# Weighted-value bursts spread over a pass of an attention pipeline, with the steps behind them moved

## The chip, the cores and the metric

The kernel runs on one core of one Trainium2 chip. TensorE (PE in the profile; PEld is its weight load), VectorE (DVE), ScalarE (ACT), GpSimd (POOL) and the queue of SyncE (SP) run side by side, each in its own written order, and wait for each other on semaphores. The metric is device time in microseconds, the median of several runs.

## The reference

There are eight batches of 512 tokens with 128 channels. Layer 0 is a gated linear scan and then a channel mix, layer 1 causal attention and then a channel mix; each part is normed, scaled and shifted by numbers made from a condition, and added back with a gate.

```
h = layernorm(x) * (1 + ca) + sa
x = x + ga * scan_block(h)            # rmsnorm, projection, tanh and sigmoid gates, scan over tokens, projection
h = layernorm(x) * (1 + cb) + sb
x = x + gb * mix(h)                   # r = sigmoid(xr @ Wr.T); k = relu(xk @ Wk.T)^2; r * (k @ Wv.T)
h = layernorm(x) * (1 + ca1) + sa1
q, k, v = split_heads(h @ Wq.T, h @ Wk.T, h @ Wv.T)   # 16 heads of 8 channels
sim = where(causal, q @ k.T / sqrt(8), -max)
e = exp(sim - max(sim))
attn = e / (sum(e) + exp(denom_bias))
x = x + ga1 * ((attn @ v) @ Wo.T + bo)
h = layernorm(x) * (1 + cb1) + sb1
x = x + gb1 * mix1(h)
```

## The kernel before, in words

**The loop.** All of a batch's work is laid out on a line of 200 slots. A pass of the loop has 40 slots (`PERIOD`), and a batch takes five passes (`DEPTH`), so that up to five batches are in flight. In each slot, for each of the five, `stage` issues what stands at position `T` of that batch's line; a constant `T_...` names the position of a step, and `T` modulo 40 is its slot in the pass. Each engine runs through the same slots in the same order, youngest batch first, and issues its own part. No scheduler moves anything: the table of constants is the order. An engine that waits holds up all that stands behind it.

**Attention.** A batch's 16 heads are handled in four groups, each over ten slots (`SLOTS`). First come nine units of row scores (`row_scores`, L822, with a causal mask added by `mask`, L805) of which VectorE takes row maxima (L1139, L1142). The units take turns in two banks, so that a unit's scores wait for the maxima of the unit two before it. GpSimd splits a group's maxima into parts, TensorE turns them (L903), ScalarE copies them (L745), and SyncE sends them into the stacked queries (L339). Then come nine units of column scores (`col_scores`, L840), from which ScalarE makes exponentials (L678), again over two banks. While one group has its column scores, the next ones have their row scores, in the same slots; a group's tenth slot is empty.

**Weighted values.** For each half of the heads (two groups, 20 slots) nine bursts of float32 matmuls (`weigh`, L864; each adds four heads at a time into `pv_bank`) make the weighted values and, in an extra column, the sums. `half_at` tells which slot of the half a position is; before the change the bursts lie in its slots 3 to 11 from `T_PV` = 134, so in positions 137 to 145, and 20 later for the second half: slots 17 to 25 and 37 to 5 of a pass. At `T_TURN` ScalarE copies the finished bank (L751), two slots later TensorE turns the four pieces (L761, into `turn`), one slot after that VectorE divides by the sums (L1151 to L1160). At `T_OC` TensorE turns the divided results (L761, into `end`, for the attention's output projection), at `T_X3` it projects them. `T_V` is the projection to v (L958 and ScalarE's copies, L719).

**Around it.** In other slots of the pass stand the steps of the younger and older batches: in slot 0 the query projection (L948) with ScalarE's copies, in slot 1 the key projection (L952), in slot 6 the scan block's input projection (L923) and three tanh (L690 to L694), in slots 8 to 10 the scan (L1185 to L1197), in slot 13 the scan block's output projection (L767 from `w_out_g`), in slot 14 its sum `x1` (L1202), in slot 21 the turn for the first mix, in slots 26 to 30 that mix, in slots 34 to 38 the second.

**Fill.** `BUSY_FIRST` lists positions of the first batch at which TensorE runs constant matmuls (`busy`, L775), whose result nobody reads.

Of the kernel before, what the change touches and what calls it, by code (L numbers as in the profile page):

```python
# [24 lines left out]
SLOTS = 10  # L25
# [20 lines left out]
          ((2, 128, 384),), ((2, 384, 512), (6, 384, 512)), ((3, 192, 448),), ((3, 448, 512), (5, 320, 512)),  # L46
          ((4, 256, 512),))
NBURST = len(BURSTS)
FIRST_BURST = 3

PERIOD = NG * SLOTS
DEPTH = 5
# [12 lines left out]
T_UZG = 46  # L65
T_SCAN = 48
T_X1 = 53
# [3 lines left out]
T_HC0 = 61  # L71
T_DIFF0 = 62
T_MIX0 = 64
T_R0 = 66
T_K0 = 68
T_KV0 = 70
# [4 lines left out]
T_HC1 = 79  # L81
T_Q = 80
T_K = 81
# [3 lines left out]
T_PART2_K = 85  # L87
T_PART3_Q = 84
T_PART3_K = 86
T_V = 88  # L90
T_STORE_Q = 85
T_STORE_K = 87
T_STACK_Q = 88
# [2 lines left out]
T_ROW = 104  # L96
T_MAX = 114
T_COL = 123
T_PV = 134
T_TURN = 146  # L100
T_LOAD_GB = 164
T_OC = 171
T_X3 = 179
T_LN3 = 181
T_STD3 = 183
# [7 lines left out]
T_KV1 = 197  # L113
T_OUT = 198
assert T_OUT < PERIOD * DEPTH

BUSY_FIRST = {T_UZG: 4, T_X1: 30, T_HC0: 28, T_R0: 20, T_K0: 5, T_KV0: 8, T_HC1: 34, T_Q: 6, T_K: 5, T_ROW: 40}
BUSY_LAST = {T_OC: 7, T_X3: 5, T_HC2: 36, T_R1: 28, T_K1: 5, T_KV1: 10}

def build(nc, x, w_in, w_norm, b_in, w_x, b_x, w_dt, b_dt, w_out, b_out, f0, c0T, wmod0,
# [3 lines left out]
    with ctx:  # L125
# [130 lines left out]
        def floor0(count):  # L256

            return max(count, 0) if isinstance(count, int) else count
# [16 lines left out]
        def group_at(T, start):  # L275

            if 0 <= T - start < PERIOD:
                return (T - start) // SLOTS, (T - start) % SLOTS
            return None, None  # L280

        def half_at(T, start):

            if 0 <= T - start < PERIOD:
                return (T - start) // (2 * SLOTS), (T - start) % (2 * SLOTS)
            return None, None
# [337 lines left out]
        def _(act):  # L624
# [38 lines left out]
            def first_part(n, b):  # L663
                act.wait_ge(s[("q_full", "k_full")[n]], b + 1)
                nc.scalar.activation(qk_part[:, n, 0], qk_full[:, n], ACT.Copy).then_inc(s["part1_done"], 1)  # L665
# [5 lines left out]
            def stage(b, q, T):  # L671
# [38 lines left out]
                elif T == T_K:  # L710
                    act.wait_ge(s["k_ps"], b + 1)
                    nc.scalar.activation(qk_full[:, 1], front[:, :], ACT.Copy).then_inc(s["k_full"], 1)
                    first_part(1, b)
                elif T == T_V:
                    act.wait_ge(s["pv_step"], floor0(2 * NBURST * (b - 1)))
                    act.wait_ge(s["v_ps"], b + 1)
                    for half in range(2):
# [3 lines left out]
                                             ACT.Copy).then_inc(s["v_done"], 1)  # L721
                elif T == T_OC:
                    act.wait_ge(s["oc_ps"], b + 1)
# [16 lines left out]
                if k == 3:  # L740
# [5 lines left out]
                                         ACT.Copy).then_inc(s["max_copied"], 1)  # L746
                h, k = half_at(T, T_TURN)
                if k == 0:
# [8 lines left out]
        def _(pe):  # L757
# [14 lines left out]
            def busy(count, dst):  # L772

                for _ in range(count):
                    pe.matmul(dst[:, P:3 * P], identb[:, :], mask_row[:, :, :].rearrange("p n c -> p (n c)").unsqueeze(1).broadcast_to([P, 2, P]), start=True, stop=True)  # L775
# [79 lines left out]
            def weigh(b, q, h, burst):  # L855

                if burst == 0:
                    pe.wait_ge(s["o_copied"], 2 * b + h)
                pe.wait_ge(s["exp_done"], NU * (NG * b + 2 * h + 1) + min(2 * (burst // 2) + 2, NU))
                for i, lo, hi in BURSTS[burst]:  # L860
                    for j in range(4):
                        unit, c0 = PROB_AT[j % 2, i]
                        c0 -= HP * i
                        mm = pe.matmul(pv_bank[32 * j:32 * (j + 1), lo:hi], v_aug[:, q, i, 4 * h + j, :],  # L864
                                       probs[:, j // 2, unit, c0 + lo:c0 + hi], start=(burst == 0),
                                       stop=(burst == NBURST - 1), skip_group_check=True)
                mm.then_inc(s["pv_step"], 1)
# [10 lines left out]
            def stage(b, q, T):  # L878
                if isinstance(b, int) and b == 0 and T in BUSY_FIRST:
                    busy(BUSY_FIRST[T], pv_bank)  # L880
                if isinstance(b, int) and b == NB - 1 and T in BUSY_LAST:
                    if T == T_OC:
                        pe.wait_ge(s["row_read"], NU * NG * NB)
                    busy(BUSY_LAST[T], row_bank[0])
                g, k = group_at(T, T_ROW)
# [4 lines left out]
                g, k = group_at(T, T_COL)  # L890
# [6 lines left out]
                g, k = group_at(T, T_MAX)  # L897
                if k == 3:
# [2 lines left out]
                    pe.wait_ge(s["max_split"], G + 1)  # L901
                    stand_alone(pe, G)
                    pe.transpose(turn_b[:, 0:P], max_wide[:, :], identb[:, :]).then_inc(s["max_ps"], 1)  # L903
                h, k = half_at(T, T_PV)
                if k is not None and FIRST_BURST <= k < FIRST_BURST + NBURST:
                    weigh(b, q, h, k - FIRST_BURST)
                h, k = half_at(T, T_TURN)
                if k == 2:

# [40 lines left out]
                elif T == T_K:  # L950
                    pe.wait_ge(s["q_full"], b + 1)
                    pe.matmul(front[:, :], wk_sb[:, :], h_ch[1][:, 1:],  # L952
                              start=True, stop=True).then_inc(s["k_ps"], 1)
                elif T == T_V:
                    pe.wait_ge(s["kv1_done"], floor0(b - 2))
# [5 lines left out]
                    mm.then_inc(s["v_ps"], 1)  # L961
                elif T == T_OC:

# [15 lines left out]
                elif T == T_KV1:  # L979
                    pe.wait_ge(s["ksq1_done"], b + 1)  # L980
                    pe.wait_ge(s["wg1_done"], b + 1)
                    by_tile(end, k_sq[1], wv_g1[:, :], "kv1_ps")

            iterations(pe, stage)

        @block.vector
        def _(dve):
# [137 lines left out]
            def stage(b, q, T):  # L1126
# [3 lines left out]
                if k is not None and k < NU:  # L1130
# [13 lines left out]
                    op.then_inc(s["row_read"], 1)  # L1144
                h, k = half_at(T, T_TURN)
                if k == 3:
# [127 lines left out]
```

## Time and profile before

| | |
|---|---|
| device time, median of 3 | 548.37 us (544.43 to 553.51) |
| the profiled execution | 553.03 us, span 551.2 us |
| TensorE busy | 457.8 us (83%) |
| VectorE busy | 385.4 us (70%) |
| ScalarE busy | 286.5 us (52%) |
| GpSimd busy | 233.0 us (42%) |
| mean granted TensorE clock | 0.876 |

The chain that ended last puts 43% on TensorE, 23% on VectorE, 12% on time in which an engine waited for nothing that the profile shows, 11% on GpSimd. Five full passes lie between 147.2 and 431.2 us; slot 6 of the third begins at 269.7 us.

### The profile page before, as it was taken

What the parts mean: (1) busy time and instruction counts of PE and PEld (TensorE: products, weight loads), DVE (VectorE), ACT (ScalarE), POOL (GpSimd) and SP (SyncE); (2) the same over time, 40 slices, a digit from 0 to 9 for tenths busy, and PEclk for the clock granted to TensorE, in tenths of its full rate; (3) what the DMA queues carried; (4) which work ended last, traced back from release to release, by engine and by line L of the source; (5) the groups of instructions that cost most, each with busy time, mean ns of one, the idle gap of its engine ahead of it and who ended that gap; (6) DMA issues with size and microseconds to landing.
All of it is one profiled execution on the core that took longest, in us unless ns stands there. A gap on an engine that the chain in (4) does not pass through costs nothing.

```text
span 551.2 us, 15181 instructions
## 1 busy us (share of the span) xinstructions
PE 457.8 (83%) x6070; PEld 265.2 (48%) x6070; DVE 385.4 (70%) x1061; ACT 286.5 (52%) x523; POOL 233.0 (42%) x366
## 2 busy tenths in 40 slices
PE   7677566878889888898989897989897986889886
PEld 3465343345345544454445544544554553444464
DVE  5664448697788987889687759995888675764222
ACT  1022501756573658456844666567647763564521
POOL 3314635635551666166715573567245403211110
PEclk9799877879886989599968797989689998978799
DMA  5200470271128004700471025401540171000000
GB/s 135 76 20 1 112 113 2 93 115 43 27 89 116 27 2 132 114 29 4 130 108 36 3 74 118 82 4 56 115 62 3 56 146 32 22 9 2 2 25 20
DMA packets 40772, 32.45 MB, mean 59 GB/s; under 512 B 7157, under 2 KB 39414, under 8 KB 40702
## 3 DMA queue, kind: packets, MB, share of 16 engines
q1 hardware_dynamic: 36782, 29.18, 24.8%
q10 hardware_dynamic: 3920, 2.31, 2.1%
q8 instruction: 48, 0.79, 0.6%
q14 instruction: 22, 0.18, 0.1%
HBM read 19.43 MB, written 11.56 MB: 56 GB/s over the span
## 4 chain that ended last, share of the span: by engine, by line
PE 43%; DVE 23%; issue 12%; POOL 11%; ACT 4%; DMA 3%; SPq 3%; POOLq 0%; DVEq 0%; ACTq 0%
PE pv_bank L864 9%; DVE row_max L1139 8%; PE col_bank L840 5%; PE row_bank L822 5%; PE end L767 4%; PE front L767 4%; POOL rstd L472 3%; SPq L339 2%; PE end L876 2%; DMA q_stack<-max_rows 2%; PE front L948 2%; PE front L761 2%; DVE stats L991 2%; DVE x_hat L1006 2%; PE row_bank L805 2%
## 5 line engine op out<-in xcount | busy, mean ns | idle before, releaser
L1139 DVE TENSOR_REDUCE row_max<-row_bank 128x1 f32<-128x384 f32 (+3 forms) x448 | 183.7, 452 | 81.5 <-PE row_bank L805 80.5
L678 ACT ACTIVATE probs<-col_bank 128x512 f32<-128x512 f32 x288 | 167.0, 593 | 114.5 <-PE col_bank L805 113.2
L822 PE MATMUL row_bank<-k_stack,q_stack 48*64 48x512 bf16 (+7 forms) x1024 | 125.3, 325 | 26.6 <-DVE row_max L1139 24.4
L840 PE MATMUL col_bank<-q_stack,k_stack 51*64 51x512 bf16 (+7 forms) x1024 | 125.6, 325 | 14.4 <-DMA q_stack<-max_rows 7.2
L864 PE MATMUL pv_bank<-probs,v_aug 128*32 128x256 f32 (+3 forms) x1536 | 99.1, 357 | 0.0
L822 PEld LDWEIGHTS row_bank<-k_stack,q_stack 48*64 48x64 bf16 x1024 | 41.0, 111 | 110.9 <-DVE row_max L1139 68.5
L805 PE MATMUL row_bank<-mask_row,identb 64*64 64x128 bf16 (+1 forms) x576 | 67.5, 231 | 0.0
L805 PE MATMUL col_bank<-mask_col,identb 64*64 64x128 bf16 (+1 forms) x576 | 67.2, 230 | 0.0
L840 PEld LDWEIGHTS col_bank<-q_stack,k_stack 51*64 51x64 bf16 x1024 | 41.1, 112 | 35.0 <-ACT probs L678 14.4
L864 PEld LDWEIGHTS pv_bank<-probs,v_aug 128*32 128x32 f32 x1536 | 33.4, 112 | 25.8 <-issue 8.5
L472 POOL TENSOR_TENSOR rstd<-var_eps,neg_half 128x4 f32<-128x4 f32 x32 | 35.9, 1122 | 17.4 <-DVE var_eps L1000 15.1
L1006 DVE TENSOR_SCALAR x_hat<-x,mean_var,rstd 128x128 f32<-128x128 f32 x96 | 31.3, 371 | 9.9 <-POOL rstd L472 9.8
L479 POOL TENSOR_TENSOR x_hat<-h_ch 128x512 f32<-128x512 f32 x14 | 14.5, 1035 | 54.3 <-ACT h_ch L647 54.3
L805 PEld LDWEIGHTS row_bank<-mask_row,identb 64*64 64x64 bf16 x576 | 34.9, 118 | 3.4 <-issue 0.4
L805 PEld LDWEIGHTS col_bank<-mask_col,identb 64*64 64x64 bf16 x576 | 35.2, 119 | 0.2
L775 PE MATMUL pv_bank<-mask_row,identb 128*128 128x256 bf16 x228 | 29.9, 291 | 3.9 <-POOL max_wide L459 3.9
L502 POOL CAST max_wide<-row_max 128x16 bf16<-128x16 f32 x32 | 9.4, 295 | 55.8 <-DVE row_max L1142 55.8
L468 POOL TENSOR_SCALAR var_eps<-mean_var 128x4 f32<-128x4 f32 x28 | 6.5, 231 | 59.5 <-DVE mean_var L997 59.5
L647 ACT ACTIVATE h_ch<-front,mod_col 128x512 f32<-128x512 f32 x16 | 12.5, 779 | 33.8 <-PE front L761 33.8
L775 PEld LDWEIGHTS pv_bank<-mask_row,identb 128*128 128x128 bf16 x228 | 23.8, 105 | 10.0 <-POOL max_wide L459 3.9
L486 POOL TENSOR_TENSOR qk_full<-qk_full,qk_part 128x512 f32<-128x512 f32 x16 | 18.5, 1157 | 20.4 <-ACT qk_part L665 20.4
L1142 DVE TENSOR_REDUCE row_max<-row_bank 128x2 f32<-128x512 f32 x32 | 21.9, 685 | 7.0 <-PE row_bank L805 7.0
(161 smaller groups left out, 762.3 us busy)
## 6 DMA issues: line engine op xcount, KB each, us to landing
k_stack<-k_parts SPq DMA_DIRECT2D x14, 384.0 KB, 8.2
q_parts<-qk_part SPq DMA_DIRECT2D x8, 384.0 KB, 2.9
q_stack<-q_parts SPq DMA_DIRECT2D x16, 192.0 KB
k_parts<-qk_part SPq DMA_DIRECT2D x7, 384.0 KB, 2.6
mod<-mod_rows SPq DMA_DIRECT2D x8, 320.0 KB, 3.3
x_in<-in_L_attn_x SPq DMA_DIRECT2D x8, 256.0 KB, 2.8
q_stack<-q_parts SPq DMA_DIRECT2D x16, 128.0 KB
q_stack<-max_rows SPq DMA_DIRECT2D x128, 3.0 KB
```

Of the source, the lines that this page charges most:

```text
L472: nc.gpsimd.tensor_tensor(rstd[n][:, :], var_eps[n][:, :], neg_half[:, :], ALU.pow).then_inc(s[f"ln{n}_rs"], 1)
L486: nc.gpsimd.tensor_tensor(qk_full[:, n], qk_full[:, n], qk_part[:, n, 0], ALU.subtract).then_inc(s["rest_done"], 1)
L678: nc.scalar.activation(probs[:, g % 2, k], col_bank[(g + k) % 2][:, :], ACT.Exp)\
L767: mm = pe.matmul(dst[:, P * t:P * (t + 1)], lhs[:, P * t:P * (t + 1)], rhs, start=True, stop=True)
L775: pe.matmul(dst[:, P:3 * P], identb[:, :], mask_row[:, :, :].rearrange("p n c -> p (n c)").unsqueeze(1).broadcast_to([P, 2, P]), start=Tru ...
L805: mm = pe.matmul(out, identb[rows, rows], m[rows, 0:len(places), :], start=False, stop=True, skip_group_check=True)
L822: pe.matmul(dst[row:row + HP, c0:c0 + size], q_stack[row:row + HALF, q, t, HP * i:HP * (i + 1)], k_stack[row:row + HALF, q, t, 0:size], st ...
L840: pe.matmul(dst[HP - row:2 * HP - row, c0:c0 + size], k_stack[row:row + KB, q, t, HP * i:HP * (i + 1)], q_stack[row:row + KB, q, t, HP * i:L],
L864: mm = pe.matmul(pv_bank[32 * j:32 * (j + 1), lo:hi], v_aug[:, q, i, 4 * h + j, :], probs[:, j // 2, unit, c0 + lo:c0 + hi], start=(burst ...
L1006: nc.vector.tensor_scalar(x_hat[n][:, t], src[:, t], mean_var[n][:, t, 0:1], rstd[n][:, t:t + 1], ALU.subtract, ALU.mult).then_inc(s[f"ln{ ...
L1139: op = nc.vector.tensor_reduce(dst[:, pair, i:i + 1], src[:, c0:c0 + HP * (i + 1)], AX_X, ALU.max)
L1142: op = nc.vector.tensor_reduce(dst[:, :, 3], src[:, :].rearrange("p (n c) -> p n c", n=2), AX_X, ALU.max)
```

## The change

The nine bursts get a constant each (`T_PV0` to `T_PV8`), in 15 slots of each 20: positions 136, 138, 139, 141, 142, 144, 146, 148, 150, which in a pass are slots 16, 18, 19, 21, 22, 24, 26, 28, 30 for the first half and 36, 38, 39, 1, 2, 4, 6, 8, 10 for the second. `T_TURN` goes from 146 to 151 (ScalarE's copy from slots 26 and 6 to 31 and 11, TensorE's turn from 28 and 8 to 33 and 13, VectorE's division from 29 and 9 to 34 and 14), `T_V` from 88 to 91 (slot 8 to 11) and `T_OC` from 171 to 175 (slot 11 to 15). Of the fill, 40 matmuls ahead of the first batch's first row scores (position 104) become 36 ahead of the second batch's turn for the first mix (position 100, just before slot 21).

```diff
--- before.py
+++ after.py
@@ -46,7 +46,6 @@
           ((2, 128, 384),), ((2, 384, 512), (6, 384, 512)), ((3, 192, 448),), ((3, 448, 512), (5, 320, 512)),
           ((4, 256, 512),))
 NBURST = len(BURSTS)
-FIRST_BURST = 3
 
 PERIOD = NG * SLOTS
 DEPTH = 5
@@ -87,7 +86,7 @@
 T_PART2_K = 85
 T_PART3_Q = 84
 T_PART3_K = 86
-T_V = 88
+T_V = 91
 T_STORE_Q = 85
 T_STORE_K = 87
 T_STACK_Q = 88
@@ -96,10 +95,18 @@
 T_ROW = 104
 T_MAX = 114
 T_COL = 123
-T_PV = 134
-T_TURN = 146
+T_PV0 = 136
+T_PV1 = 138
+T_PV2 = 139
+T_PV3 = 141
+T_PV4 = 142
+T_PV5 = 144
+T_PV6 = 146
+T_PV7 = 148
+T_PV8 = 150
+T_TURN = 151
 T_LOAD_GB = 164
-T_OC = 171
+T_OC = 175
 T_X3 = 179
 T_LN3 = 181
 T_STD3 = 183
@@ -113,8 +120,10 @@
 T_KV1 = 197
 T_OUT = 198
 assert T_OUT < PERIOD * DEPTH
-
-BUSY_FIRST = {T_UZG: 4, T_X1: 30, T_HC0: 28, T_R0: 20, T_K0: 5, T_KV0: 8, T_HC1: 34, T_Q: 6, T_K: 5, T_ROW: 40}
+BURST_AT = (T_PV0, T_PV1, T_PV2, T_PV3, T_PV4, T_PV5, T_PV6, T_PV7, T_PV8)
+assert list(BURST_AT) == sorted(BURST_AT) and T_PV8 < T_TURN < T_PV0 + 2 * SLOTS
+
+BUSY_FIRST = {T_UZG: 4, T_X1: 30, T_HC0: 28, T_R0: 20, T_K0: 5, T_KV0: 8, T_HC1: 34, T_Q: 6, T_K: 5, T_HC0 + PERIOD - 1: 36}
 BUSY_LAST = {T_OC: 7, T_X3: 5, T_HC2: 36, T_R1: 28, T_K1: 5, T_KV1: 10}
 
 
@@ -901,9 +910,10 @@
                     pe.wait_ge(s["max_split"], G + 1)
                     stand_alone(pe, G)
                     pe.transpose(turn_b[:, 0:P], max_wide[:, :], identb[:, :]).then_inc(s["max_ps"], 1)
-                h, k = half_at(T, T_PV)
-                if k is not None and FIRST_BURST <= k < FIRST_BURST + NBURST:
-                    weigh(b, q, h, k - FIRST_BURST)
+                for burst in range(NBURST):
+                    h, k = half_at(T, BURST_AT[burst])
+                    if k == 0:
+                        weigh(b, q, h, burst)
                 h, k = half_at(T, T_TURN)
                 if k == 2:
```

The names in the rows below: `row_bank` and `col_bank` are scores and masks, `pv_bank` a burst (32 rows by its columns), `turn<-ident,o_heads` the turn of a half's results, `end<-ident,o_tok` the turn of the divided results, `front<-hn_ch,w_in_sb` the scan block's input projection. Lines of the changed kernel are 9 or 10 higher.

First place: TensorE in slots 4 and 5, up to the input projection that opens slot 6. Before:

```order
L840 MATMUL col_bank<-q_stack,k_stack 64x512 x2
L805 MATMUL row_bank<-mask_row,identb 64x64 x2
L805 MATMUL col_bank<-mask_col,identb 64x64 x2
L864 MATMUL pv_bank<-probs,v_aug 32x64 x4
L864 MATMUL pv_bank<-probs,v_aug 32x192 x4
L822 MATMUL row_bank<-k_stack,q_stack 64x512 x2
L840 MATMUL col_bank<-q_stack,k_stack 64x64 x2
L840 MATMUL col_bank<-q_stack,k_stack 64x448 x2
L805 MATMUL row_bank<-mask_row,identb 64x64 x2
L805 MATMUL col_bank<-mask_col,identb 64x128 x2
L864 MATMUL pv_bank<-probs,v_aug 32x256 x4
L923 MATMUL front<-hn_ch,w_in_sb 96x512
```

Now, from the mask of slot 3 on:

```order
L814 MATMUL col_bank<-mask_col,identb 64x64 x2
L831 MATMUL row_bank<-k_stack,q_stack 64x512 x2
L849 MATMUL col_bank<-q_stack,k_stack 64x512 x2
L814 MATMUL row_bank<-mask_row,identb 64x64 x2
L814 MATMUL col_bank<-mask_col,identb 64x64 x2
L873 MATMUL pv_bank<-probs,v_aug 32x128 x8
L831 MATMUL row_bank<-k_stack,q_stack 64x512 x2
L849 MATMUL col_bank<-q_stack,k_stack 64x64 x2
L849 MATMUL col_bank<-q_stack,k_stack 64x448 x2
L814 MATMUL row_bank<-mask_row,identb 64x64 x2
L814 MATMUL col_bank<-mask_col,identb 64x128 x2
L933 MATMUL front<-hn_ch,w_in_sb 96x512
```

The burst behind slot 5's scores is gone, the one of slot 4 is a later one of the nine, and in slot 3, whose mask is the first row, none follows.

Second place: TensorE in slot 8, from the turn of the maxima that ends slot 7. Before, with the projection to v and the turn of the second half's results:

```order
L903 MATMUL turn<-identb,max_wide 128x128
L958 MATMUL end<-wv_sb,h_ch 64x64 x16
L822 MATMUL row_bank<-k_stack,q_stack 64x384 x2
L822 MATMUL row_bank<-k_stack,q_stack 64x128 x2
L840 MATMUL col_bank<-q_stack,k_stack 64x128 x2
L840 MATMUL col_bank<-q_stack,k_stack 64x384 x2
L805 MATMUL row_bank<-mask_row,identb 64x2x64 x2
L805 MATMUL col_bank<-mask_col,identb 64x2x64 x2
L761 MATMUL turn<-ident,o_heads 128x128 x4
```

Now:

```order
L912 MATMUL turn<-identb,max_wide 128x128
L831 MATMUL row_bank<-k_stack,q_stack 64x384 x2
L831 MATMUL row_bank<-k_stack,q_stack 64x128 x2
L849 MATMUL col_bank<-q_stack,k_stack 64x128 x2
L849 MATMUL col_bank<-q_stack,k_stack 64x384 x2
L814 MATMUL row_bank<-mask_row,identb 64x2x64 x2
L814 MATMUL col_bank<-mask_col,identb 64x2x64 x2
L873 MATMUL pv_bank<-probs,v_aug 32x64 x4
L873 MATMUL pv_bank<-probs,v_aug 32x192 x4
```

A burst stands in the place of both; v's projection is now the first of slot 11, the turn the last of slot 13.

Third place: VectorE from the scan (`feed`) to the row maxima of slot 10, and what now stands around x1 (`x<-x_in,front`) in slots 13 to 15. Before:

```order
L1188 SCALAR_TENSOR_TENSOR feed<-dt_tanh,u_tanh 32x512
L1139 TENSOR_REDUCE row_max<-row_bank 128x1 x2
L1192 SCALAR_TENSOR_TENSOR state<-keep,feed 32x512
L1139 TENSOR_REDUCE row_max<-row_bank 128x1 x2
L1151 TENSOR_TENSOR denom<-turn,exp_bias 128x32
L1155 RECIPROCAL denom_inv<-denom 128x32
L1160 TENSOR_TENSOR o_tok<-turn,denom_inv 128x4x64
L1197 SCALAR_TENSOR_TENSOR y<-g_tanh,state 32x512
L1139 TENSOR_REDUCE row_max<-row_bank 128x1 x4
```

Now:

```order
L1016 TENSOR_SCALAR x_hat<-x_in,mean_var,rstd 128x128 x4
L1212 TENSOR_TENSOR x<-x_in,front 128x512
L1149 TENSOR_REDUCE row_max<-row_bank 128x1
L1161 TENSOR_TENSOR denom<-turn,exp_bias 128x32
L1165 RECIPROCAL denom_inv<-denom 128x32
L1170 TENSOR_TENSOR o_tok<-turn,denom_inv 128x4x64
L1149 TENSOR_REDUCE row_max<-row_bank 128x1
```

The three rows of the division (`denom`, `denom_inv`, `o_tok`) stood between the scan and the gate `y`, and stand now behind x1 and the row maxima of slot 14; TensorE's turn of `o_tok` comes in slot 15.

## Rows read from the trace of the kernel before

**Rows 1.** Windows view, five full passes: stretch, length, busy us by engine (xinstructions), PEclk.

```profile
147.20:431.20 284.00, 251.51 (x3575) 140.84 (x3571) 229.38 (x625) 176.66 (x325) 142.88 (x216) 0.87 0.31 65
```

**Rows 2.** The same view: slots 26 to 36, then later passes by stretch.

```profile
242.20:256.20 14.00, 10.71 (x155) 7.09 (x153) 12.50 (x37) 9.49 (x19) 10.69 (x17) 1.00 0.08 25
256.20:269.70 13.50, 13.50 (x210) 6.65 (x203) 8.67 (x23) 10.34 (x20) 8.86 (x14) 1.00 0.20 57
269.70:285.40 15.70, 12.21 (x163) 7.42 (x163) 14.06 (x34) 9.36 (x18) 5.61 (x9) 0.78 0.56 121
285.40:299.00 13.60, 13.46 (x202) 7.01 (x198) 10.74 (x37) 6.17 (x12) 5.04 (x7) 0.75 0.36 58
299.00:315.30 16.30, 13.28 (x155) 8.37 (x153) 13.04 (x38) 9.80 (x20) 10.62 (x16) 0.81 0.09 24
329.10:344.60 15.50, 12.16 (x163) 7.38 (x163) 14.07 (x34) 9.42 (x18) 5.62 (x9) 0.78 0.56 122
344.60:355.80 11.20, 10.72 (x198) 5.78 (x199) 10.73 (x38) 6.20 (x12) 5.05 (x7) 1.00 0.50 71
```

**Rows 3.** The same view, third full pass, before and after the clock fell.

```profile
269.70:278.50 8.80, 6.02 (x111) 3.50 (x111) 8.27 (x21) 6.73 (x14) 4.74 (x5) 1.00 0.36 121
278.50:292.20 13.70, 12.86 (x119) 7.41 (x120) 10.90 (x34) 5.34 (x10) 2.13 (x6) 0.50 0.77 118
```

**Rows 4.** Timeline (start, us, engine, line): bursts at 1.00 and 0.50.

```profile
267.12 0.64 PE L864 MATMUL pv_bank<-probs,v_aug 128*32 128x256 f32 x8
...
286.52 1.08 PE L864 MATMUL pv_bank<-probs,v_aug 128*32 128x256 f32 x8
```

**Rows 5.** Timeline, PE, slots 8 to 11; at the end the idle time before.

```profile
273.50 0.24 PE L840 MATMUL col_bank<-q_stack,k_stack 51*64 51x128 bf16 x2 [0.53 <-ACT probs L678]
...
274.62 0.66 PE L761 MATMUL turn<-ident,o_heads 128*128 128x128 f32 x4 [0.65 <-ACT max_rows L745]
...
276.05 0.41 PE L822 MATMUL row_bank<-k_stack,q_stack 48*64 48x320 bf16 x4 [0.37 <-DVE row_max L1139]
...
277.82 0.32 PE L822 MATMUL row_bank<-k_stack,q_stack 48*64 48x320 bf16 x2 [1.03 <-DVE row_max L1139]
...
278.86 1.08 PE L761 MATMUL end<-ident,o_tok 128*128 128x128 f32 x4 [0.56 <-DVE o_tok L1160]
```

**Rows 6.** Timeline, slot 0: ScalarE's copy of q, TensorE's key projection.

```profile
262.36 0.60 ACT L707 ACTIVATE qk_full<-front 128x512 f32<-128x512 f32 x1 [0.83 <-PE front L948]
...
263.17 1.12 PE L952 MATMUL front<-h_ch,wk_sb 128*128 128x512 f32 x2
```

**Rows 7.** Timeline, DVE, slots 9 to 14: normalisation (first, last), layer norm, x1.

```profile
277.70 0.17 DVE L1151 TENSOR_TENSOR denom<-turn,exp_bias 128x32 f32<-128x32 f32 x1
...
278.29 0.42 DVE L1160 TENSOR_TENSOR o_tok<-turn,denom_inv 128x256 f32<-128x256 f32 x1
...
281.42 1.11 DVE L1006 TENSOR_SCALAR x_hat<-x_in,mean_var,rstd 128x128 f32<-128x128 f32 x4
...
282.87 0.69 DVE L1202 TENSOR_TENSOR x<-x_in,front 128x512 f32<-128x512 f32 x1 [0.35 <-PE front L767]
```

**Rows 8.** Timeline, PE, slot 27: turn of the maxima, waiting for GpSimd.

```profile
245.00 0.22 PE L903 MATMUL turn<-identb,max_wide 128*128 128x128 bf16 x1 [0.92 <-POOL max_wide L512]
```

**Rows 9.** Timeline, PE, slots 32 and 34: row scores, waiting for VectorE.

```profile
250.35 0.30 PE L822 MATMUL row_bank<-k_stack,q_stack 48*64 48x256 bf16 x2 [0.56 <-DVE row_max L1139]
...
251.61 0.40 PE L822 MATMUL row_bank<-k_stack,q_stack 48*64 48x512 bf16 x2 [0.71 <-DVE row_max L1139]
```

**Rows 10.** Timeline of the first batch, and the tile view's line on key landings.

```profile
67.00 1.56 ACTq L313 DMA_DIRECT2D k_stack<-k_parts  x2
...
73.57 1.09 PE L761 MATMUL front<-ident,x_hat 128*128 128x128 f32 x4 [4.85 <-DVE x_hat L1006]
74.45 5.86 PE L775 MATMUL pv_bank<-mask_row,identb 128*128 128x256 bf16 x40
...
DMA to landing us min/median/max: 9.1/10.7/12.3
```

## Prediction

> **What bounds the kernel now.** First the loop as a whole. Five passes of its 40 slots run full, with five batches in flight, from 147.2 to 431.2 us: 284.0 us, so 56.8 us a pass, in which TensorE is busy 251.5 us and VectorE 229.4 us [rows 1]. TensorE thus has work in 89% of the time, and 45.9 us of VectorE's work a pass is a floor that is not reached. Either engine alone would allow a shorter pass; they are busy in different slots.
>
> Second the stretches of a pass [rows 2]. I cut it at the slots where bursts begin and end: slots 37 to 5 (nine bursts), 6 to 16 (none), 17 to 25 (nine), 26 to 36 (none). In 37 to 5 TensorE has no gap: 13.50 of 13.50 us, VectorE 8.67. In 6 to 16 it is the other way round: 15.70 us, VectorE 14.06, TensorE 12.21. In 26 to 36 VectorE works 13.04 of 16.30 and TensorE 13.28. So TensorE sets the first stretch, VectorE and its chains the second and fourth, and the third is shared.
>
> Third the clock, in the same rows. The granted share is 1.00 in slots 37 to 5 and 0.71 to 0.82 in most others. In the third full pass it was 1.00 up to 278.5 us and 0.50 (1.2 of 2.4 GHz) from there to 292.2 [rows 3]; it fell after 8.8 us in which TensorE was busy for 6.02. A burst takes 0.64 us at the upper level and 1.08 at the lower [rows 4]. What that costs is seen by setting passes side by side: slots 17 to 25 took 13.6 us at a mean grant of 0.75 and 11.2 at 1.00, slots 26 to 36 took 16.3 at 0.81 and 14.0 at 1.00 [rows 2].
>
> Fourth the gaps just before the fall [rows 5]: 0.53 us for an exponential, 0.65 for ScalarE's copies ahead of the turn of the results, 0.37 and 1.03 for row maxima on VectorE, 0.56 for the normalised results ahead of the output projection's turn. Five short gaps, 3.14 us, in slots 8 to 11.
>
> The Trainium skill ("TensorE: Matmul & The Clock Gate", section "Why this matters for your kernels") asks, against a fall of the clock in mid-kernel, only that no long gap stand between bursts of matmuls. This trace differs: the longest gap ahead of the fall at 278.5 was 1.03 us. The same page's section "A second HAM failure mode: psum-queue depth-cycling" tells of many short idle times that bring the clock down, and with that the trace agrees.
>
> **The change part by part.**
>
> *Bursts.* The same nine lie in slots 36, 38, 39, 1, 2, 4, 6, 8, 10 and 16, 18, 19, 21, 22, 24, 26, 28, 30. No burst waits for more than before: the score step ahead of it already waits for the exponentials it needs.
>
> (a) Slots 37 to 5. The bursts of slots 3 and 5 leave a stretch without gaps: 2 x 0.64 = 1.28 us gained. Slot 0's leaves too, but there the key projection waits for ScalarE's copy of q, which ended at 262.96, and it began at 263.17 [rows 6]: at most 0.2 us, taken as nothing. Slot 37's burst comes back in 36. The first half's normalisation, 1.01 us of VectorE [rows 7], now stands in slot 34 instead of 29 and delays the row maxima after it; the burst in slot 36 hides 0.64 of this, so some 0.2 is lost (none to 0.4). That is 1.1 us a pass; six passes have this stretch full of bursts (the five and the one ahead of them): **-6.6 us**, between -8 and -5.
>
> (b) Slots 6 to 16. TensorE gets four bursts, 2.6 us, against gaps of 3.14; the v projection, moved from slot 8 to 11, stands where the gap of 1.03 was. VectorE's 14.06 us stay, so the stretch does not shorten: taken as nothing, at the upper clock.
>
> (c) Slots 17 to 25. Four bursts leave, but VectorE has 10.73 us in the 11.2 of the pass with a full clock [rows 2], and a chain over GpSimd to the third turn of maxima ends with TensorE waiting 0.92 us already [rows 8]. What bursts give up, that wait takes. Nothing, again at the upper clock.
>
> (d) Slots 26 to 36. The burst of slot 30 and the turn of results, now in slot 33, go into gaps of 0.56 and 0.71 us [rows 9]; the one in 28 takes the turn's old place, the one in 26 stands ahead of the wait on GpSimd. 14.0 us stay 14.0.
>
> (e) The clock. With full clock all through, (b) to (d) would be 26.7 us (15.5 + 11.2) and 14.0; with 13.5 for slots 37 to 5 a pass is 54.2 instead of 56.8: 2.6 us, 13 us in five passes. Bounds: nothing, where it falls as often as now, and 13. I take four fifths, 2.1 us a pass, **-10.4 us**, nearer the upper end because the gaps of [rows 5] and [rows 9], those ahead of the falls, are the ones that get filled.
>
> *Results turned five slots later, output projection's turn four.* ScalarE's copy leaves slot 6, where three tanh stand, for slot 11. But VectorE normalises in slot 14, behind x1 (0.69 us), and TensorE turns the result in slot 15, one slot behind instead of two. After the first projection TensorE has some 2 us of other work; VectorE has x1, a row step about as long and 1.01 of normalising, 2.4 us, and up to 1.1 of layer norm ahead of it [rows 7]. So TensorE waits 0.4 to 1.5 us there, where it waited 0.56 in slot 11. In itself this costs nothing, since VectorE sets that stretch; it is the weak point of (e).
>
> *Fill.* 40 constant matmuls took 5.86 us from 74.45, and the first row scores follow them, at 80.3 [rows 10]. These would not have come sooner: the two key transfers were issued within 1.56 us from 67.0, and the later landed 12.3 us after its issue, at about 80. The 36 now stand before the turn that began at 73.57 after a gap of 4.85 us, and are hidden, or delay it into a slack of the same size; what is lost is the cover ahead of 80.3, so that the first scores may run at the lower clock. 0 to +3 us (score matmuls at half rate for one spell); **+1**.
>
> Sum: 553.0 (the profiled execution; span 551.2) - 6.6 - 10.4 + 1 = **537**. That execution lies 0.8% above the median of the three shown, 548.4. I keep its sum: a clock that stays up takes away what may differ between executions.
>
> **The rivals.**
>
> *The bursts only trade places (0.28).* VectorE, GpSimd and the wait in slot 15 leave TensorE as many gaps, elsewhere, and the clock falls once or twice a pass as now. For it: (b) to (d) gain nothing without the clock. Against it: the filled gaps are just those ahead of two falls. 553 - 6.6 + 1 = 547. By the Trainium skill's rule on long gaps, in the table cited above, gaps this short would not matter, the moves could not change the clock, and 547 would be the time.
>
> *More than the clock (0.12).* Slots 37 to 5 unburdened let VectorE run ahead, and the pass goes halfway from 54.2 - 1.1 to VectorE's floor of 45.9: some 50 to 51. At 51, 553 - 5 x 5.8 + 1 = 525.
>
> *Slower (0.08).* The wait in slot 15. If VectorE comes there more than 1 us after TensorE in each pass, the clock falls later than now, in slot 15 instead of 9, and stays down through slots 17 to 30: 13.6 for 17 to 25, 16.3 for 26 to 36 and, with its own wait, 16.3 for 6 to 16, each pass: 46.2 for slots 6 to 36, against 56.8 - 13.5 = 43.3 now, +2.9 x 5 = 14.5. With -6.6 and +2 for the fill: 563.
>
> **How the numbers follow.** My own case (0.52) spreads from 528 to 543 by its bounds. A measurement here tells about 2% from no change: below 537.4 is faster, above 559.3 slower, against the median of 548.4. Of my case six tenths lie below (0.31), and all of the 525; a little of the 547 too: 0.48 faster. Slower is the last rival, 0.07. The rest, 0.45, is within 2%. For 8 in 10 the range takes all of my case, most of the 547 (to 549) and most of the 525 (from 521): 521 to 549.
>
> **What would show it.** Slots 37 to 5 near 12.4 us instead of 13.5. Granted clock of the five full passes above 0.94 instead of 0.87; if it stays near 0.87, (e) is wrong and the first rival holds. A gap ahead of the turn in slot 15, of 0.4 to 1.5 us; over 1 us in each pass, with a fall behind it, is the last rival. First row scores still at about 80 us. A pass below 52 us would show that the VectorE bound in (b) was no bound.

## The result and the profile after

The changed kernel takes **534.81 us** (median of six runs, 533.32 to 541.61), the kernel before 549.24 beside it: a ratio of 0.9751, with a 95% interval of 0.9705 to 0.9798. The forecast was 537, from 521 to 549. (A ratio, here and below, leaves out runs that took over 1.5% longer than the fastest of their kernel, and the profiled execution of before, 553.03 us, is such a run.) The profiled execution took 535.92 us, 17.1 less than that of before. Between the medians the gain is 14.4, so nearly 3 of what the two traces show belong to that one execution of before and not to the change.

The page of the changed kernel: span, busy time, granted clock in 40 slices, shares of the chain that ended last.

```profile
span 534.1 us, 15173 instructions
...
PE 435.0 (81%) x6066; PEld 255.5 (48%) x6066; DVE 381.0 (71%) x1061; ACT 288.4 (54%) x523; POOL 234.0 (44%) x366
...
PEclk9699977699889899999988999999899969978899
...
PE 37%; DVE 28%; issue 12%; POOL 12%; ACT 4%; DMA 3%; SPq 2%; POOLq 0%; DVEq 0%; ACTq 0%
```

TensorE is busy 22.8 us less, with the same matmuls and four constant ones fewer: they ran at the upper clock for longer. VectorE's share of the chain rose from 23% to 28%, TensorE's fell from 43% to 37%.

The windows view, in the columns of [rows 1]: first the five full passes, then the four stretches of [rows 2] in a pass whose clock stayed up, then the time ahead of the full passes and behind them.

```profile
148.40:415.00 266.60, 229.39 (x3574) 130.53 (x3570) 225.01 (x622) 176.92 (x324) 143.62 (x215) 0.96 0.32 69
200.40:212.10 11.70, 11.31 (x166) 6.04 (x166) 7.96 (x22) 9.02 (x18) 7.95 (x10) 1.00 0.20 54
212.10:227.80 15.70, 11.68 (x207) 6.65 (x209) 15.02 (x39) 10.75 (x20) 6.81 (x13) 1.00 0.60 133
227.80:236.40 8.60, 8.27 (x161) 4.89 (x157) 8.35 (x33) 4.97 (x10) 3.81 (x5) 1.00 0.54 87
236.40:252.20 15.80, 13.07 (x191) 7.77 (x189) 13.60 (x38) 10.68 (x20) 11.85 (x19) 1.00 0.08 24
...
0.00:148.40 148.40, 106.51 (x1054) 66.53 (x1054) 95.23 (x278) 51.59 (x90) 66.77 (x103) 0.87 0.30 67
415.00:534.00 119.00, 99.13 (x1446) 58.46 (x1442) 60.77 (x162) 59.86 (x110) 23.63 (x49) 0.90 0.17 36
```

Between the two traces the gain is all in the full passes: 266.6 us against the 284.0 of [rows 1], 53.3 a pass against 56.8. Their granted clock is 0.96 instead of 0.87. The time ahead of them is 1.2 longer. Two of the five passes ran wholly at the upper clock and took 51.9 us each.

In slots 37 to 5 a pass takes 11.7 us instead of 13.5, and TensorE has gaps there now. Slots 17 to 25 take 8.6, slots 26 to 36 take 15.8; the fastest such stretches of [rows 2] took 11.2 and 14.0, at the same clock. Slots 6 to 16, where four bursts went, take 15.7 as before.

The wait that the forecast called its weak point, in slot 15: first TensorE's turn of the divided results, then VectorE's work ahead of it (timelines of the same pass).

```profile
226.23 0.63 PE L770 MATMUL end<-ident,o_tok 128*128 128x128 f32 x4 [1.61 <-DVE o_tok L1170]
```

```profile
223.62 0.67 DVE L1212 TENSOR_TENSOR x<-x_in,front 128x512 f32<-128x512 f32 x1
224.44 0.69 DVE L1149 TENSOR_REDUCE row_max<-row_bank 128x1 f32<-128x512 f32 x1 [0.16 <-PE row_bank L814]
225.05 0.18 DVE L1161 TENSOR_TENSOR denom<-turn,exp_bias 128x32 f32<-128x32 f32 x1
225.27 0.35 DVE L1165 RECIPROCAL denom_inv<-denom 128x32 f32<-128x32 f32 x1
225.66 0.42 DVE L1170 TENSOR_TENSOR o_tok<-turn,denom_inv 128x256 f32<-128x256 f32 x1
```

TensorE stands idle for 1.61 us, in each of the five passes, while VectorE does x1, a row maximum and the division in turn.

Where the gain of slots 17 to 25 went is seen in the timeline of TensorE in slots 26, 27 and 33:

```profile
237.17 1.16 PE L776 MATMUL front<-ffn_w,ffn_out 128*128 128x128 f32 x8 [0.77 <-DVE ffn_out L1119]
...
240.43 0.22 PE L912 MATMUL turn<-identb,max_wide 128*128 128x128 bf16 x1 [0.72 <-POOL max_wide L521]
...
247.26 0.63 PE L770 MATMUL turn<-ident,o_heads 128*128 128x128 f32 x4 [0.94 <-ACT o_heads L760]
```

TensorE comes sooner and waits there for VectorE's mix, for GpSimd's parts of the maxima, and for ScalarE's copy ahead of the moved turn of results.

The clock still fell now and then. Windows view of the third full pass, ahead of, during and behind two falls:

```profile
262.10:270.20 8.10, 6.54 (x133) 3.13 (x125) 7.31 (x20) 7.08 (x14) 7.38 (x11) 1.00 0.42 148
270.20:273.60 3.40, 3.40 (x58) 2.29 (x52) 3.08 (x6) 0.76 (x2) 0.09 (x1) 0.50 0.11 28
273.60:280.40 6.80, 5.03 (x84) 3.25 (x80) 6.21 (x18) 4.76 (x9) 0.87 (x4) 1.00 1.00 134
280.40:283.80 3.40, 3.40 (x53) 1.62 (x43) 3.15 (x14) 1.66 (x5) 1.26 (x2) 0.50 0.99 147
```

The first begins in slot 10, the second just behind the wait in slot 15. TensorE had no gap in either (3.40 of 3.40 us busy); before, the fall in this pass lasted 13.7 us, with TensorE busy for 12.86 of them [rows 3].

### The profile page after: what moved, and what is told of

The parts are those of the page before. It is cut to its first block, busy times and chain, and to the rows that moved or that the text cites. A ratio compares the mean times of both kernels' runs of the same rounds, so it can differ in the third digit from the quotient of the medians.

```text
span 534.1 us, 15173 instructions
## 1 busy us (share of the span) xinstructions
PE 435.0 (81%) x6066; PEld 255.5 (48%) x6066; DVE 381.0 (71%) x1061; ACT 288.4 (54%) x523; POOL 234.0 (44%) x366
## 4 chain that ended last, share of the span: by engine, by line
PE 37%; DVE 28%; issue 12%; POOL 12%; ACT 4%; DMA 3%; SPq 2%; POOLq 0%; DVEq 0%; ACTq 0%
DVE row_max L1149 8%; PE pv_bank L873 7%; PE row_bank L831 5%; PE col_bank L849 5%; POOL rstd L481 4%; PE end L776 3%; DVE stats L1001 3%; PE front L776 2%; DVE x_hat L1016 2%; PE front L958 2%; PE front L770 2%; PE front L962 2%; SPq L348 2%; PE end L770 2%; DVE feed L1198 2%
## 5 line engine op out<-in xcount | busy, mean ns | idle before, releaser
L831 PE MATMUL row_bank<-k_stack,q_stack 48*64 48x512 bf16 (+7 forms) x1024 | 120.3, 311 | 23.6 <-DVE row_max L1149 17.0
L849 PE MATMUL col_bank<-q_stack,k_stack 51*64 51x512 bf16 (+7 forms) x1024 | 117.9, 307 | 14.3 <-DMA q_stack<-max_rows 7.9
L873 PE MATMUL pv_bank<-probs,v_aug 128*32 128x256 f32 (+3 forms) x1536 | 97.4, 352 | 0.0
L831 PEld LDWEIGHTS row_bank<-k_stack,q_stack 48*64 48x64 bf16 x1024 | 39.7, 109 | 104.9 <-DVE row_max L1149 64.0
L814 PE MATMUL row_bank<-mask_row,identb 64*64 64x128 bf16 (+1 forms) x576 | 65.0, 222 | 0.0
L814 PE MATMUL col_bank<-mask_col,identb 64*64 64x128 bf16 (+1 forms) x576 | 64.2, 219 | 0.0
L849 PEld LDWEIGHTS col_bank<-q_stack,k_stack 51*64 51x64 bf16 x1024 | 39.0, 107 | 31.3 <-ACT probs L687 10.8
L814 PEld LDWEIGHTS row_bank<-mask_row,identb 64*64 64x64 bf16 x576 | 33.5, 113 | 3.2 <-issue 0.8
L814 PEld LDWEIGHTS col_bank<-mask_col,identb 64*64 64x64 bf16 x576 | 33.2, 112 | 0.1
```

Of the source, the lines that this page charges most:

```text
L814: mm = pe.matmul(out, identb[rows, rows], m[rows, 0:len(places), :], start=False, stop=True, skip_group_check=True)
L831: pe.matmul(dst[row:row + HP, c0:c0 + size], q_stack[row:row + HALF, q, t, HP * i:HP * (i + 1)], k_stack[row:row + HALF, q, t, 0:size], st ...
L849: pe.matmul(dst[HP - row:2 * HP - row, c0:c0 + size], k_stack[row:row + KB, q, t, HP * i:HP * (i + 1)], q_stack[row:row + KB, q, t, HP * i:L],
```

## The experiments

The question is what brought the gain: the spread bursts or the moved steps; and of the bursts, their places as such or the clock. Each run is compared with the kernel before on the same chip.

**Moved steps alone.** The bursts go back to nine neighbouring slots, all else stays changed.

```diff
-T_PV0 = 136
+T_PV0 = 137
...
-T_PV3 = 141
...
-T_PV8 = 150
+T_PV3 = 140
...
+T_PV8 = 145
```

> The changed kernel with the nine bursts back in neighbouring slots (17 to 25 and 37 to 5); the v projection, the turn of results, the output projection's turn and the fill stay where the change put them. Theory A (it is the bursts: they leave slots where TensorE has no gap, and their new places keep the clock up): nearly all of the gain goes, 545 to 552 us, slots 37 to 5 back at 13.4 us, granted clock of the full passes below 0.91. Theory B (it is the moved steps: ScalarE's copy leaves the slot of the three tanh, and VectorE's division leaves the scan): most of the gain stays, 533 to 540, slots 37 to 5 back at 13.4 but 6 to 25 as in the changed kernel, about 25.

Measured: 550.03 us, ratio 1.0024 (0.9973 to 1.0075). In the time the moved steps alone bring nothing; of the change, the spread bursts carry the gain. The trace has a part that neither theory named (windows view, the time ahead of the full passes; the passes themselves stand further below):

```profile
0.00:152.26 152.26, 107.62 (x1055) 66.39 (x1055) 95.11 (x278) 51.25 (x90) 66.99 (x103) 0.85 0.30 66
```

The full passes took 276.4 us at a grant of 0.93, where theory A expected less than 0.91 and the profiled execution of before had 284.0 at 0.87; the time ahead of them was 5 us longer than there. So the moved steps may help the clock in the passes; what lengthens the time ahead was not tried, and part of it differs between executions (see the fill, at the end).

**One half spread.** In one kernel only the first half's bursts are spread (slots 16 to 30), in the other only the second half's (36 to 10); the other half lies in nine neighbouring slots.

```diff
+BURST_HALF = ((136, 138, 139, 141, 142, 144, 146, 148, 150), (137, 138, 139, 140, 141, 142, 143, 144, 145))
...
-                    h, k = half_at(T, BURST_AT[burst])
-                    if k == 0:
...
+                        if T == BURST_HALF[h][burst] + 2 * SLOTS * h:
```

(In the second kernel the two rows of the table are exchanged.)

> The changed kernel with only the first half's bursts spread (slots 16 to 30) and the second half's back in 37 to 5. Theory A: slots 37 to 5 stay at 13.4 us, so 1.7 us a pass of the gain is lost, and slots 6 to 16 have no bursts and lose the clock: 541 to 547. Theory B: as the changed kernel in slots 6 to 25, 536 to 542.

> The changed kernel with only the second half's bursts spread (36 to 10) and the first half's back in 17 to 25. Theory A: slots 37 to 5 at 11.7 us keep 1.7 us a pass, and bursts in 6 to 10 keep the clock there; slots 17 to 20 grow by about 1.2, slots 26 to 36 shrink by 1.8: 534 to 540, so this half carries most of the gain. Theory B says nothing between the halves; it expects 533 to 540 for this one and the one with the first half alone.

Measured: first half spread 543.94 us, ratio 0.9918 (0.9882 to 0.9953); second half spread 539.12, ratio 0.9838 (0.9764 to 0.9912). The first is within 2% of the kernel before, the second is not clear of 2% either way; both times lie where theory A had them. The windows view of the five full passes: moved steps alone, first half spread, second half spread, and of the last one a pass with the clock up.

```profile
152.30:428.70 276.40, 234.38 (x3571) 135.18 (x3571) 227.45 (x624) 176.99 (x325) 143.08 (x215) 0.93 0.32 66
```

```profile
151.50:424.80 273.30, 230.43 (x3574) 133.64 (x3571) 227.58 (x625) 177.01 (x325) 142.97 (x215) 0.96 0.32 66
```

```profile
152.20:421.10 268.90, 233.39 (x3575) 134.12 (x3571) 225.88 (x625) 176.26 (x325) 143.88 (x215) 0.94 0.32 68
263.90:315.80 51.90, 44.34 (x717) 25.30 (x715) 45.07 (x129) 35.36 (x66) 30.46 (x46) 1.00 0.34 74
```

Spreading the second half gives a pass of 51.9 us where the clock stays up, as both together do. So at the upper clock the first half's spread adds nothing: what slots 17 to 25 gain by it, slots 26 to 36 give back. What it does bring in the passes goes with a higher granted clock (0.93 to 0.96 with the first half alone, 0.94 to 0.96 from the second half alone to both).

**The output projection's turn two slots later.** This takes the wait of 1.61 us out of slot 15.

```diff
-T_OC = 175
+T_OC = 177
```

> The changed kernel with the output projection's turn two slots later still, in slot 17 in place of 15, so that the 1.58 us in which TensorE waits there for VectorE's division fill with the scores and the burst of slot 16. Theory A1 (the wait costs nothing in itself, since VectorE sets slots 6 to 20): the gap ahead of that turn is gone, the time within 2 us of the changed kernel, but for falls of the clock behind it: 531 to 536. Theory A2 (the wait is on the path): about 1 us a pass, 526 to 530.

Measured: 526.11 us, ratio 0.959 (0.9509 to 0.967), below both kernels. Five full passes and then slots 6 to 16 and 17 to 25 of one with the clock up (windows view), and the moved turn in slot 17 (TensorE's timeline):

```profile
147.90:407.60 259.70, 223.11 (x3571) 127.48 (x3572) 224.75 (x624) 176.80 (x325) 144.68 (x218) 0.99 0.33 71
259.90:274.10 14.20, 11.23 (x207) 6.28 (x199) 13.74 (x36) 10.34 (x20) 6.91 (x13) 1.00 0.53 131
274.10:284.00 9.90, 8.83 (x165) 5.33 (x161) 9.65 (x36) 5.44 (x11) 3.84 (x5) 1.00 0.67 97
```

```profile
275.10 0.60 PE L770 MATMUL end<-ident,o_tok 128*128 128x128 f32 x4
```

The turn waits for nothing now, and the clock falls once in five passes. But a pass at the upper clock is only 0.3 us shorter (51.55 against 51.87): slots 6 to 16 take 14.2 instead of 15.7, and slots 17 to 25 take 9.9 instead of 8.6. The time is the one that theory A2 named. But of the 6.9 us that the five passes gain against the changed kernel, 0.3 a pass make only 1.5; either the clock or the wait itself could be behind the other 5, and the run on the wait below tells them apart.

**The clock alone.** Constant matmuls go into TensorE's gaps of the kernel *before*; no burst and no step is moved. (The text on record names some of their slots wrongly: they open slots 9, 10, 11, 31, 33 and 34.)

```diff
+HOLD = {T_OC - 2: 3, T_OC - 1: 9, T_OC: 4, T_TURN + 5: 5, T_TURN + 7: 6, T_R1: 6}
...
+                if T in HOLD:
+                    busy(HOLD[T], pv_bank)
```

> The kernel before with constant matmuls put into TensorE's gaps of slots 10, 11, 15, 32, 34 and 36, nothing else moved; no step and no burst lies elsewhere than in the kernel before. Theory C (of what the change gained in the five full passes, about a third is that the clock no longer falls, the rest the places): the clock stays up here with the bursts where they were, a pass takes 54.1 us instead of 56.8, and the time is about 552.7 - 13 = 537 to 541. Rival D (the clock costs nothing by itself, the chains on VectorE and GpSimd set the passes and the clock merely looks low where TensorE idles): the added matmuls only lie in waits or delay the scores behind them, 548 to 555, with the granted clock of the five passes up or not. If the clock falls none the less, the granted clock stays below 0.92 and the run decides nothing.

Measured: **533.86 us**, ratio 0.9757 (0.9691 to 0.9823). That is as much as the change gained, with the bursts where they were; the interval alone is not clear of 2%, but the granted clock sets the two apart: over the whole run it was 0.943 to 0.958 in the four runs, and 0.878 to 0.900 in the seven of the kernel before beside them. The windows view: five full passes, then a pass with the clock up by its four stretches.

```profile
146.20:415.40 269.20, 245.04 (x3736) 142.44 (x3736) 228.48 (x624) 176.39 (x325) 144.01 (x218) 0.99 0.32 68
...
304.10:317.50 13.40, 13.40 (x206) 6.63 (x203) 8.57 (x23) 10.25 (x20) 8.87 (x14) 1.00 0.21 58
317.50:331.80 14.30, 11.71 (x179) 7.22 (x179) 13.78 (x34) 9.56 (x18) 5.65 (x9) 1.00 0.50 122
331.80:343.20 11.40, 10.76 (x200) 5.83 (x198) 10.93 (x38) 6.04 (x11) 5.28 (x8) 1.00 0.58 83
343.20:356.90 13.70, 12.71 (x169) 8.54 (x170) 12.20 (x36) 9.47 (x19) 10.52 (x16) 1.00 0.09 28
```

The edit adds 33 matmuls a pass, and the records of five passes show 161 more (3736 against the 3575 of [rows 1]; some are missing). With them TensorE is busy 6.5 us less, and the passes take 269.2 us instead of 284.0. The theory that the clock costs nothing by itself falls. The other one named too small a share: with the clock up, the places of before give a pass of 52.9 us (two of the five, in stretches of 13.4, 14.3, 11.4 and 13.7; the first and the last of the five took 54.0 and 53.5, and the middle one 56.0 with a fall), where the expectation had 54.1. In the profiled execution of before the clock had thus cost 3.9 us of each 56.8, and the new places are worth 1.0 (52.9 to 51.9, both from inner passes). The added matmuls can delay other work here, so 52.9 is at most too high; then the places are worth less, not more.

**The wait in slot 15, filled.** The changed kernel, with constant matmuls in that wait.

```diff
+                if T == T_OC:
+                    busy(14, pv_bank)
```

> The changed kernel with 14 constant matmuls put ahead of the turn of the divided results in slot 15, in TensorE's wait of 1.58 us there. Theory A1 (that wait costs almost nothing but for the falls of the clock behind it): the falls in the full passes mostly vanish, passes of 51.5 to 51.9 us instead of a mean of 53.3, 527 to 530. Rival A2 (the wait costs its own length in each pass, which is why moving the output projection's turn two slots later gained 9 us): the wait is as long as before, now with matmuls in it, and the time stays at 533 to 537.

Measured: 528.62 us, ratio 0.9646 (0.9595 to 0.9696). TensorE's timeline in slot 15, and the windows view of the five full passes and of slots 6 to 16:

```profile
223.54 1.70 PE L784 MATMUL pv_bank<-mask_row,identb 128*128 128x256 bf16 x14
225.22 0.63 PE L770 MATMUL end<-ident,o_tok 128*128 128x128 f32 x4
```

```profile
150.80:412.30 261.50, 231.19 (x3641) 134.27 (x3641) 225.14 (x623) 176.76 (x324) 144.21 (x215) 0.99 0.33 70
211.10:226.80 15.70, 13.30 (x221) 7.95 (x225) 15.02 (x39) 10.76 (x20) 6.81 (x13) 1.00 0.62 133
```

The wait is about as long as it was, 1.70 us of matmuls in place of 1.61 of idling, and slots 6 to 16 take the same 15.7. Yet the five passes take 5.1 us less than in the changed kernel, at a grant of 0.99. Taking the wait away gains only 0.3 us a pass at the upper clock (51.87 to 51.55 above). So the wait costs little by its length; it costs by the clock behind it.

**The fill.** Both kernels have the turn in slot 17. One has the 40 constant matmuls back ahead of the first row scores, the other has both fills.

```diff
-BUSY_FIRST = {T_UZG: 4, T_X1: 30, T_HC0: 28, T_R0: 20, T_K0: 5, T_KV0: 8, T_HC1: 34, T_Q: 6, T_K: 5, T_HC0 + PERIOD - 1: 36}
+BUSY_FIRST = {T_UZG: 4, T_X1: 30, T_HC0: 28, T_R0: 20, T_K0: 5, T_KV0: 8, T_HC1: 34, T_Q: 6, T_K: 5, T_ROW: 40}
```

(The second: `T_HC0 + PERIOD - 1: 36, T_ROW: 40`.)

> The kernel with the output projection's turn two slots later, and the 40 constant matmuls of the fill where they lay before the change, ahead of the first row scores. If the moved fill costs what the trace of the changed kernel shows (the third pass begins 1.3 us later), this is 1 to 1.5 us below the kernel with the turn two slots later alone: about 525. Rival: nothing of it is left at the end, since the start of the first full pass is set by transfers, and both agree within 0.5 us.

> As the last one, but with both fills, 36 constant matmuls ahead of the second batch's turn for the first mix and 40 ahead of the first row scores. If the fill in slot 21 hides in the wait for the first mix's norm, and the one ahead of the scores in the wait for the keys, this is the fastest of all, 523 to 525, by a granted clock that is up through the first row scores and the slots ahead of them. Rival: the two together are 12 us of matmuls in a wait of 10.4 us, and the first row scores come 1 to 2 us later: 526 to 528.

Measured: old fill 526.09 us, ratio 0.9607 (0.9563 to 0.9651); both fills **521.92**, ratio 0.9554 (0.9491 to 0.9617). The first agrees with the moved fill (526.11, ratio 0.959), as its rival said: where the fill lies costs nothing that can be measured. The second has the lowest median of all, below the 523 to 525 expected, though its interval overlaps with theirs. Its five full passes (windows view) run wholly at the upper clock:

```profile
146.60:404.60 258.00, 221.95 (x3571) 126.54 (x3571) 222.88 (x624) 176.88 (x325) 144.33 (x216) 1.00 0.33 71
```

That is 51.6 us a pass, with nothing left for the clock to give there.

## Why the forecast came out, step by step

The forecast was 537, and 534.81 was measured. In its own terms it had 5.5 us from places in the five passes (1.1 each) and 10.4 from the clock. With the 52.9 of the kernel before and the 51.9 of the changed one, both at the upper clock, the 17.4 us gained there divide into 5 x 1.0 = 5 from places and 12.4 from the clock. The forecast was made against the profiled execution of before, and that split is of the two traces. Against the median of before the gain is 14.4, which leaves some 9 for the clock (an estimate: 14.4 less the 5 of the places). The sixth 1.1 of the places, in the pass ahead of the full ones, is not seen: the time ahead grew by 1.2, where the forecast with the fill had it the same. The two terms of the five passes hold; the steps that they were summed from hold only in part. That the places came to 1.0 for 1.1 a pass is in good part luck: (a) to (d) missed by -0.6, +1.4, -2.8 and +2.1 us, taken against the passes at the upper clock, and these nearly cancel.

**(a) Slots 37 to 5: undersized.** 1.1 us a pass was forecast, near 12.4 us; the stretch takes 11.7, 1.7 less than the 13.4 that it takes with the clock up. Two bursts left, 1.28 us; if slot 0 gave the 0.2 that was left out, and the normalisation in slot 34 did not cost the 0.2 that was taken off, that makes 1.5 of the 1.7. Only the sum is measured.

**(b) Slots 6 to 16: missed.** The step took the 15.70 us of [rows 2] as set by VectorE's 14.06. That row had a granted clock of 0.78. With the clock up the places of before take 14.3 there: no bound at 15.7. The changed kernel does take 15.7, and with the turn two slots later 14.2: the wait in slot 15 has put the 1.4 back. Two misjudgements met: the stretch could shorten, and the wait is not free within it (it gives most back in slots 17 to 25, 9.9 with the later turn and 8.6 here). The sign set for this, passes below 52 us, came too, but by slots 37 to 5 and 17 to 25, not by this stretch.

**(c) Slots 17 to 25: missed, by 2.6 to 2.8 us.** "What bursts give up, that wait takes" was wrong: 8.6 us instead of 11.2 to 11.4. VectorE's 10.73 us in [rows 2] were work that it did in that time, not work that belongs to those slots; now it does 8.35 there and more in the neighbouring stretches (15.02 and 13.60). Some 1.3 of the 2.8 go with the wait in slot 15, by the same 9.9.

**(d) Slots 26 to 36: missed, by 1.8 to 2.1 the other way.** The wait on GpSimd is where it was (0.72 us in slot 27, [rows 8] had 0.92), but 0.77 for VectorE's mix and 0.94 for ScalarE's copy in slot 33 stand beside it. Taken together (c) and (d) are 24.4 us against 25.1 with the clock up: the forecast of nothing is near for the pair and wrong for each. The run with only the second half spread shows the same: 51.9 without the first half's moves.

**(e) The clock: right in mechanism, its limit too small.** Forecast were 2.1 us a pass out of at most 2.6; between the two traces it gave 2.5 out of 3.9, against the median of before nearer 1.9 (the estimate of 9, in five passes). The limit was too small because of (b): stretches with a fallen clock had been read as set by VectorE. The granted clock, 0.96, is above the 0.94 that was asked for, and filling the gaps of the kernel before with work of no use gives the same time, so it is the gaps in the filled slots that had brought the clock down; which of the six slots matters was not tried. The longest gap ahead of the fall in [rows 5] was 1.03 us, and the fall at 270.2 us in the changed kernel came behind gaps of 0.92 and less. (The gaps of [rows 9] stand in a pass whose clock stayed up; the fall at 309.3 us came behind their like a pass later, 0.56 and 0.71 us at 307.24 and 308.50.) By the long-gap rule of the Trainium skill ("TensorE: Matmul & The Clock Gate", section "Why this matters for your kernels") such gaps would not matter; the runs here differ from it. With the same page's section "A second HAM failure mode: psum-queue depth-cycling", on many short idle times, they agree.

**The wait in slot 15: size near, its price in the wrong place.** 0.4 to 1.5 us was forecast and 1.61 came, in each pass. That met the condition of the "slower" rival (over 1 us), but its consequence followed in two passes of five only, and such a fall lasted 3.4 to 6.8 us, not through to slot 30. Filling the wait gave 6 us of the time, taking it away 9 (534.81 to 528.62 and 526.11; these come from different comparisons, but the ratios, 0.9751, 0.9646 and 0.959, stand in the same order).

**The fill: +1, between 0 and +3.** As forecast the first row scores came near 80 us, at 79.4, and at the lower clock (granted 0.50 from 79 to 84 us, where the kernel before had 1.00). TensorE's timeline shows the fill, the turn and the first scores; the profile puts the wait down to the transfer of the queries, where the forecast had named the keys:

```profile
68.05 6.12 PE L784 MATMUL pv_bank<-mask_row,identb 128*128 128x256 bf16 x36
74.01 0.60 PE L770 MATMUL front<-ident,x_hat 128*128 128x128 f32 x4
79.41 0.64 PE L831 MATMUL row_bank<-k_stack,q_stack 48*64 48x512 bf16 x2 [4.81 <-DMA q_stack<-q_parts]
```

The full passes begin 1.2 us later, but this delay can't be put down to the fill: with the old fill and the later turn they begin at 148.7 us, and the time is the same. With the same instructions ahead of them they began at 148.4 us in the changed kernel and at 150.8 in the one with the filled wait.

**The rivals.** "The bursts only trade places" falls with the clock at 0.96. "More than the clock", 525, did not come, though its time is what the kernel gives once slot 15 is mended; the way there is the clock, not VectorE running ahead. The slower one had its wait and not its price.

## What to carry to other kernels

Before a stretch is put down to an engine that is busy in it, look at the granted clock in the same row: a stretch read at a fallen clock shows what it costs, not what bounds it. Whether the clock is the cause can be tried by itself, by filling the gaps with work of no use: here that gave as much as a reordering of the loop. After such a reordering look for the new gaps, and give a result a slot or two more before it is used: one wait of 1.6 us, nearly harmless by its length, went with some 6 to 9 us of 535.

## What the runs showed that was not expected

In [rows 5] the clock fell behind gaps none of which was longer than 1.03 us, and the same wait of 1.61 us was followed by a fall in two passes and not in the three others. Why it falls in some passes and not in others stays open.

More work on TensorE made the kernel faster: 33 matmuls added to each pass, 14.8 us less in five passes, and even TensorE's busy time fell, from 251.5 to 245.0 us.
